# One load queue with the ids first, and high and low parts for the variance of tiles 0 to 5 and the output of tiles 0 to 4

### What does this kernel compute?

```python
h = concat(token_table[ids], cat_table[ids])            # 1024 x 256
x = layernorm(h)
Q, K = xpos(x @ W_Q), xpos(x @ W_K, downscale=True)      # rotation tables
V = x @ W_V
Y = (Q @ K.T * decay) @ V                                # causal, per head
Yn = (Y - mean_head(Y)) / sqrt(var_head(Y) + 1e-5) * gn_weight + gn_bias
h = h + (silu(x @ W_G) * Yn) @ W_O
x = layernorm(h)
q, s = int8_rows(x);  r, u = int8_columns(rhs)
out = h + (q @ r) * s * u
```

### Which lines change?

The weights of the projections and rotation table 0 move from ScalarE's DMA queue into SyncE's, behind the ids; the later tables wait for other gathers than before. The variance of tiles 0 to 5 and the output of tiles 0 to 4 are made from rounded high parts (copied by ScalarE) and low parts (subtracted by GpSimd). All tiles are now normalised on VectorE, and ScalarE makes every 1/std of the first norm. `WARM_UP` goes from 26 to 27, and the lists in `ORDER` are laid out anew for every engine but SyncE. The steps added to them are `square_high`, `round_ones`, `high_o` and `high_z` on ScalarE and `square_low`, `low_o` and `low_z` on GpSimd.

```diff
-WARM_UP = 26
+WARM_UP = 27
...
-NORM_ACT = (2, 3, 4, 5, 6, 7)
+NORM_ACT = ()
...
-FAST1 = 2
+FAST1 = 5
+VAR_SPLIT = (0, 1, 2, 3, 4, 5)
+OUT_SPLIT = (0, 1, 2, 3, 4)
...
             sp.dma_start(ids_sb[:, :], ids).then_inc(loaded_ids, 16)
-            sp.wait_ge(gathered[1], 16)
+            sp.dma_start(wqk_sb[:, :, :], w_qk).then_inc(loaded_qk, 16)
+            sp.dma_start(wv_sb[:, :, :], w_v).then_inc(loaded_v, 16)
+            sp.wait_ge(gathered[0], 16)
+            load_rot(0)
+            sp.dma_start(wg_sb[:, :, :], w_g).then_inc(loaded_g, 16)
+            sp.wait_ge(gathered[2], 16)
             load_rot(1)
             sp.dma_start(cols_sb[:, :], cols).then_inc(loaded_cols, 16)
-            sp.wait_ge(gathered[4], 16)
+            sp.wait_ge(gathered[5], 16)
             load_rot(2)
...
+            def square_low(t):
+                after(y2_hi_done, 1 + VAR_SPLIT.index(t))
+                after(var_done, t - RING + 1)
+                nc.gpsimd.tensor_tensor(y2_lo[:, t % RING, :], y2[:, t % RING, :], y2_hi[:, t % RING, :].bitcast(F32),
+                                        ALU.subtract).then_inc(y2_lo_done, 1)
+
+            def low_o(_):
+                pool.wait_ge(high_o_done, 1)
+                nc.gpsimd.tensor_tensor(wo_lo[:, :, :], wo_sb[:, :, :], wo_hi[:, :, :].bitcast(F32), ALU.subtract)\
+                  .then_inc(low_o_done, 1)
+
+            def low_z(t):
+                after(z_hi_done, 1 + OUT_SPLIT.index(t))
+                after(out_done, t - RING + 1)
+                nc.gpsimd.tensor_tensor(z_lo[:, t % RING, :, :], zT[:, t % RING, :, :],
+                                        z_hi[:, t % RING, :, :].bitcast(F32), ALU.subtract).then_inc(z_lo_done, 1)
...
             def variance(t):
-                after(loaded_cols, 16)
-                pe.wait_ge(y2_done, t + 1)
-                pe.matmul(ps_var(t), cols_sb[:, 2 * HG:], y2[:, t % RING, :], start=True, stop=True).then_inc(var_done, 1)
+                if t in VAR_SPLIT:
+                    after(ones_rounded, 1)
+                    pe.wait_ge(y2_lo_done, 1 + VAR_SPLIT.index(t))
+                    pe.matmul(ps_var(t), ones_r[:, :], y2_hi[:, t % RING, :], start=True, stop=False)
+                    ins = pe.matmul(ps_var(t), ones_r[:, :], y2_lo[:, t % RING, :], start=False, stop=True)
+                else:
+                    after(loaded_cols, 16)
+                    pe.wait_ge(y2_done, t + 1)
+                    ins = pe.matmul(ps_var(t), cols_sb[:, 2 * HG:], y2[:, t % RING, :], start=True, stop=True)
+                ins.then_inc(var_done, 1)
 
             def output(t):
-                after(wo_centred, 1)
                 bank_t_read()
-                pe.wait_ge(z_done, t + 1)
-                for k in range(KC):
-                    ins = pe.matmul(ps_out, zT[:, t % RING, k, :], wo_sb[:, k, :], start=(k == 0), stop=(k == KC - 1))
+                if t in OUT_SPLIT:
+                    after(low_o_done, 1)
+                    pe.wait_ge(z_lo_done, 1 + OUT_SPLIT.index(t))
+                    for n, (z, w) in enumerate(((z_hi, wo_hi), (z_hi, wo_lo), (z_lo, wo_hi))):
+                        for k in range(KC):
+                            ins = pe.matmul(ps_out, z[:, t % RING, k, :], w[:, k, :],
+                                            start=(n + k == 0), stop=(n == 2 and k == KC - 1))
+                else:
+                    after(wo_centred, 1)
+                    pe.wait_ge(z_done, t + 1)
+                    for k in range(KC):
+                        ins = pe.matmul(ps_out, zT[:, t % RING, k, :], wo_sb[:, k, :], start=(k == 0), stop=(k == KC - 1))
                 ins.then_inc(out_done, 1)
...
+            def square_high(t):
+                act.wait_ge(y2_done, t + 1)
+                after(var_done, t - RING + 1)
+                nc.scalar.copy(y2_hi[:, t % RING, :], y2[:, t % RING, :]).then_inc(y2_hi_done, 1)
...
+            def high_z(t):
+                act.wait_ge(z_done, t + 1)
+                after(out_done, t - RING + 1)
+                nc.scalar.copy(z_hi[:, t % RING, :, :], zT[:, t % RING, :, :]).then_inc(z_hi_done, 1)
...
-            act.dma_start(wqk_sb[:, :, :], w_qk).then_inc(loaded_qk, 16)
-            act.dma_start(wv_sb[:, :, :], w_v).then_inc(loaded_v, 16)
-            act.dma_start(rot_sb[:, 0, :], rot_t[:, 0, :]).then_inc(loaded_rot[0], 16)
-            act.dma_start(wg_sb[:, :, :], w_g).then_inc(loaded_g, 16)
             nc.scalar.preload_act_table_set("abs_reciprocal_sqrt_and_small")
```

More of the change, by code:

```diff
@@ L45 @@
     "tensor": """
[L46 to L55, removed]
@@ L56 @@
-        project_qk_rest 7  transpose_q 0  output 1  ffn 0  recall 3  recall 4  update 4  retain 3  retain 4
-        update 5  variance 3  transpose_q 1  transpose_qk 6  variance 4  ffn 1  transpose_qk 7  scores 5  recall 5
-        recall 6  scores 6  output 2  scores 7  update 6  retain 5  retain 6  variance 5  output 3  variance 6
+        transpose_x 0  project_qk 0  project_qk_low 0  project_qk_rest 0  transpose_x 1  project_qk 1
+        project_qk_low 1  gate_product 0  project_qk_rest 1  transpose_qk 0  project_v 0  transpose_x 2  update 0
@@ new lines @@
+        project_v 1  project_qk 2  transpose_x 3  project_v 2  project_qk_low 2  project_qk_rest 2  project_v 3
+        transpose_x 4  transpose_qk 1  project_qk 3  project_qk_low 3  project_qk_rest 3  gate_product 1
+        transpose_qk 2  gate_product 2  project_qk 4  scores 0  project_qk_low 4  project_qk_rest 4  gate_product 3
+        project_v 4  transpose_x 5  update 1  retain 0  project_qk 5  project_qk_low 5  return_rhs 0  transpose_x 6
+        gate_product 4  project_qk_rest 5  project_v 5  transpose_x 7  gate_product 5  project_v 6  transpose_qk 3
@@ new lines @@
+        gate_product 6  project_v 7  gate_product 7  variance 0  transpose_qk 4  scores 1  project_qk 6
+        project_qk_low 6  project_qk_rest 6  scores 2  recall 1  recall 2  update 2  retain 1  update 3  retain 2
+        scores 3  project_qk 7  transpose_qk 5  variance 1  project_qk_low 7  project_qk_rest 7  variance 2
+        output 0  scores 4  recall 3  update 4  retain 3  update 5  recall 4  transpose_qk 6  transpose_q 0
+        retain 4  update 6  ffn 0  transpose_qk 7  scores 5  variance 3  output 1  scores 6  variance 4  output 2
@@ L59 @@
+        scores 7  recall 5  recall 6  retain 5  retain 6  transpose_q 1  output 3  ffn 1  variance 5  variance 6
         transpose_q 2  output 4  ffn 2  recall 7  retain 7  output 5  transpose_q 3  variance 7  ffn 3  output 6
-        transpose_q 4  transpose_q 5  ffn 4  output 7  transpose_q 6  ffn 5  ffn 6  transpose_q 7  ffn 7""",
+        transpose_q 4  transpose_q 5  ffn 4  output 7  ffn 5  transpose_q 6  ffn 6  transpose_q 7  ffn 7""",
     "vector": """
-        split_qk 0  stats1 0  mean_v 0  aggregate1 0  stats1 1  mean_v2 0  aggregate1 1  normalise1 0  centre_v 0
@@ L63 @@
[L63 to L76, removed]
-    "scalar": """
[L78 to L89, removed]
@@ L90 @@
-    "gpsimd": """
[L91 to L98, removed]
+        stats1 0  aggregate1 0  split_qk 0  normalise1 0  stats1 1  split_qk 1  split_low 0  aggregate1 1  mean_v 0
@@ new lines @@
+        normalise1 1  mean_v2 0  rotate 0  split_low 1  centre_v 0  stats1 2  stats1 3  aggregate1 2  aggregate1 3
+        split_v 0  normalise1 2  rotate 1  normalise1 3  stats1 4  split_low 2  stats1 5  aggregate1 4  stats1 6
+        aggregate1 5  stats1 7  add_state 0  split_low 3  aggregate1 6  normalise1 4  aggregate1 7  rotate 2
+        rotate 3  split_low 4  normalise1 5  quantise_rhs 0  copy_masked 0  rotate 4  normalise1 6  centre_o 0
+        add_state 1  split_low 5  split_low 6  normalise1 7  rotate 5  split_low 7  copy_masked 1  scale_y 0
@@ new lines @@
+        rotate 6  copy_masked 2  add_state 2  add_state 3  gate_y 0  copy_masked 3  scale_y 1  rotate 7  residual 0
+        scale_y 2  row_maximum 0  row_scale 0  add_state 4  copy_masked 4  add_state 5  row_inverse 0  gate_y 1
+        gate_y 2  add_state 6  dequantise 0  copy_masked 5  residual 1  scale_y 3  copy_masked 6  row_maximum 1
+        residual 2  scale_y 4  gate_y 3  row_scale 1  row_maximum 2  row_inverse 1  copy_masked 7  row_scale 2
+        gate_y 4  row_inverse 2  residual 3  dequantise 1  scale_y 5  row_maximum 3  scale_y 6  row_scale 3
@@ new lines @@
+        residual 4  row_inverse 3  gate_y 5  dequantise 2  row_maximum 4  gate_y 6  residual 5  row_scale 4
+        row_maximum 5  row_inverse 4  row_scale 5  dequantise 3  row_inverse 5  scale_y 7  residual 6  row_maximum 6
+        gate_y 7  row_scale 6  dequantise 4  row_inverse 6  residual 7  dequantise 5  row_maximum 7  row_scale 7
+        row_inverse 7  dequantise 6  dequantise 7  add_result 7""",
+    "scalar": """
+        high_of_qk 0  rstd1 0  split_high 0  rstd1 1  high_of_g 0  split_high 1  high_of_v 0  rstd1 2  copy_qk 0
```

(68 more changed lines are left out.)

### What does the profiler show before the change?

How to read it: one execution, slowest core, us unless ns; L and a number is a source line. 1 busy time by engine, 2 the same in 40 slices (tenths; PEclk the granted TensorE clock), 3 DMA queues, 4 the chain that set the end, 5 groups by cost and what they waited for, 6 DMA issues and landing times.

```text
span 86.7 us, 2168 instructions; the slowest of 8 cores (84.7 to 86.7 us)
## 1 busy us (share of the span) xinstructions
PE 74.0 (85%) x810; PEld 57.9 (67%) x810; DVE 50.3 (58%) x132; ACT 45.2 (52%) x113; POOL 48.4 (56%) x82
## 2 busy tenths in 40 slices
PE   4999518998699999999999999999999999956420
PEld 4999406877579799897677675858676767533100
DVE  0003298489687797610164748693566797986440
ACT  0513019322783739583966273917565775796210
POOL 4057778178765123050435494679399757199810
PEclk9999995699999999999999999999999999999855
DMA  0789478737699800000000000001020000101231
GB/s 0 205 235 253 155 160 236 165 136 166 165 222 269 329 9 0 0 8 0 0 0 4 8 0 0 0 8 60 4 68 0 8 0 0 60 0 60 77 104 60
DMA packets 3833, 7.01 MB, mean 81 GB/s; under 512 B 624, under 2 KB 2032, under 8 KB 3824
## 3 DMA queue, kind: packets, MB, share of 16 engines
q1 hardware_dynamic: 2864, 4.40, 16.7%
q10 hardware_dynamic: 576, 1.44, 6.1%
q0 software_dynamic: 384, 1.05, 5.4%
HBM read 5.84 MB, written 1.05 MB: 79 GB/s over the span
## 4 chain that ended last, share of the span: by engine, by line
PE 41%; DVE 18%; issue 13%; POOL 11%; DMA 11%; ACT 3%; DVEq 0%; POOLq 0%
DMA h<-in_table,ids_sb 6%; PE bank_s L668 6%; DMA ids_sb<-in_ids 5%; POOL ya L400 4%; PE bank_s L657 4%; PE bank_s L697 4%; PE bank_t L676 4%; DVE deq L580 3%; PE bank_y L726 3%; PE bank_qk L642 3%; PE bank_qk L637 3%; POOL sT L389 3%; PE bank_qk L647 3%; PE bank_y L719 3%; DVE rot_sin L521 2%
## 5 line engine op out<-in xcount | busy, mean ns | idle before, releaser
L384 POOL TENSOR_TENSOR qk_rot<-rot_cos,rot_sin 128x512 f32<-128x512 f32 x8 | 10.4, 1302 | 9.0 <-DVE rot_sin L521 9.0
L350 POOL DMA_INDIRECT h<-in_table,ids_sb x8 | 8.2, 1029 | 5.6 <-DMA ids_sb<-in_ids 3.4
L400 POOL TENSOR_SCALAR ya<-yn,cols_sb 128x128 f32<-128x128 f32 x16 | 7.5, 478 | 6.5 <-DVE yn L545 6.5
L389 POOL TENSOR_SCALAR_AFFINE_SELECT sT<-sT 128x768 f32<-128x768 f32 x8 | 6.9, 863 | 6.1 <-ACT sT L844 6.1
L765 PE MATMUL bank_t<-zeros 128*128 128x128 f32 x52 | 8.7, 348 | 1.1 <-DVE zeros L588 1.1
L765 PEld LDWEIGHTS bank_t<-zeros 128*128 128x128 f32 x52 | 8.5, 261 | 1.1 <-DVE zeros L588 1.1
L733 PE MATMUL bank_t<-wo_sb,zT 128*128 128x257 f32 x32 | 8.6, 391 | 0.0
L844 ACT COPY sT<-bank_s 128x768 f32<-128x768 f32 x8 | 6.4, 796 | 4.3 <-PE bank_s L697 4.3
L520 DVE TENSOR_TENSOR rot_cos<-bank_qk,rot_sb 128x512 f32<-128x512 f32 x8 | 5.5, 688 | 3.9 <-issue 2.9
L528 DVE TENSOR_TENSOR sT<-bank_s,upper 128x256 f32<-128x256 f32 x8 | 3.4, 422 | 6.6 <-PE bank_s L697 6.5
L637 PE MATMUL bank_qk<-wqk_hi,xT_hi 128*128 128x512 f32 x16 | 6.1, 463 | 0.9 <-issue 0.5
(11 more groups left out here) (95 smaller groups left out, 180.2 us busy)
## 6 DMA issues: line engine op xcount, KB each, us to landing
rot_sb<-in_rot_t SPq DMA_DIRECT2D x7, 384.0 KB, 7.1
out<-h SPq DMA_DIRECT2D x8, 128.0 KB, 1.7
wqk_sb<-in_w_qk ACTq DMA_DIRECT2D x1, 512.0 KB, 5.4
rot_sb<-in_rot_t ACTq DMA_DIRECT2D x1, 384.0 KB
wv_sb<-in_w_v ACTq DMA_DIRECT2D x1, 256.0 KB
wg_sb<-in_w_g ACTq DMA_DIRECT2D x1, 256.0 KB
wo_sb<-in_w_o SPq DMA_DIRECT2D x1, 256.0 KB, 5.3
rhs_sb<-in_rhs SPq DMA_DIRECT2D x1, 256.0 KB, 6.2
```

Of the source, the lines that this page charges most:

```text
L350: pool.indirect_dma_start(h0[:, t, 0:D], None, table, bass.IndirectOffsetOnAxis(ap=ids_sb[:, t:t + 1], axis=0))\
L384: nc.gpsimd.tensor_tensor(qk_rot[:, t % DEEP, :], rot_cos[:, t % RING, :], rot_sin[:, t % RING, :], ALU.add).then_inc(rot_added, 1)
L389: nc.gpsimd.affine_select(out=sT[:, t % RING, 0:ACT_BANKS, :, :], in_=sT[:, t % RING, 0:ACT_BANKS, :, :], compare_op=ALU.is_ge, fill=0.0, ...
L400: ins = nc.gpsimd.tensor_scalar(ya[:, t % RING, half], yn[:, t % RING, half], cols_sb[:, g:g + 1], cols_sb[:, HG + g:HG + g + 1], ALU.mult ...
```

### How fast was the old version?

| what | value |
|---|---|
| time, median of 3 runs | 88.42 us (88.38 to 91.41) |
| the profiled execution's own time | 88.61 us |
| its span, slowest core | 86.7 us |
| TensorE (PE) busy | 74.0 us, 85% of the span |
| VectorE (DVE), ScalarE (ACT), GpSimd (POOL) busy | 50.3, 45.2, 48.4 us |
| GpSimd busy, 40 to 48, 48 to 56, 56 to 64, 64 to 72 us | 3.18, 5.25, 6.08, 6.37 us |
| plain fp32 output product (L733), 4 passes a tile | 32 in all, mean 391 ns each |
| plain fp32 variance product (L726), 2 passes a tile | 16 in all, mean 405 ns each |
| read from HBM, written | 5.84 MB, 1.05 MB |

### What did the forecast say?

TensorE was taken to bound the kernel from about 26 to 72 us, after waits for data. From 88.4 us, 1.8 (loads 1.5, normalisation 0.3) and 1.6 (half of the products' 3.2) gave 85.0 us, range 82.6 to 88.0.

### What happened to the run time?

Run time went down by 1.5%.

| | before | after |
|---|---|---|
| median of 20 executions each | 89.81 us | 88.30 us |
| ratio, 95% interval | | 0.985 (0.980 to 0.989) |
| the profiled execution's own time | 88.61 us | 86.79 us |
| its span, slowest core | 86.7 us | 85.0 us |
| its span, fastest core | 84.7 us | 81.6 us |

The change saves about 1.4 us, 1.5%. The forecast was 3.4 us, 3.8%. (The ratio, like the ratios further down, compares undisturbed executions alone, seven of the new kernel with a median of 87.21 us; the medians of the table are over all of them.)

What follows compares the result with a forecast made beforehand.

Steps and rivals of the forecast that it cites:

- the normalisation: Before 26 us: normalising tiles 2 to 7 on VectorE without a shift step saves 0.3 us.
- The front: Before 26 us: ids ahead of the weights in one queue land in 2.2 us for 4.12, saving 1.9 us.
- net 1.5 us: The front's 1.9 us, less what later gathers and tables lose by needing the same bandwidth until 30 us.
- The middle: TensorE, 26 to 72 us: five outputs made from parts save 1.4 us and six variances 1.8 us, together 3.2 us.
- The price on GpSimd: Eleven subtractions and a weight split add 9.4 us to GpSimd; half of the 3.2 us is lost to waits.
- strongest way to the slow side: GpSimd bounds from 48 us on, its 9.4 us exceeding idle time by about 5 us: 90.4 us; chance of slower 0.10.

### Why was the prediction wrong?

The main cause first. The change gains 1.4 us, and the rounded products are the part without which nothing of it is left: they save 1.2 us in the later stretch of the kernel (53.2 us for 54.4 us with the same lists and plain products), and with plain products the new kernel ran at 1.013 of the old one (0.990 to 1.036). The new order of the loads adds 0.4 to 1.1 us: with the loads put back as they were, the new kernel ran at 0.990 of the old one (0.983 to 0.996; the medians of the compared executions, 88.57 and 88.81 us, give 0.997), and with the new loads at 0.985. Together these are 1.6 to 2.3 us, beside 1.4 us measured; the rest went into the new lists and the normalisation. The forecast of 3.4 us had 1.5 us for the loads, 1.6 us for the products and 0.3 us for the normalisation.

**The front.** The prediction took 1.9 us for ids that no longer travel beside the weights, gave 0.4 us back for later tables, and booked 1.5 us. The first part was right: the ids landed in 2.4 us for 4.1 (2.2 was taken), and the first transpose moved from 11.8 to 9.4 us, 0.6 us of it by VectorE's new list. The step that failed is "net 1.5 us", which took the gain of one milestone on one core for the gain of the slowest of eight. Tile 1 needs the table of tile 0 as well, and that table is now asked for only when the first gather has landed. Where it and the gate's weights land early, tile 1 starts at 13.5 us and the core ends at 81.6 us; where they land 2 us later, it starts at 15.8 us, TensorE has idled 3.3 us, is granted 0.50 and 0.66 of its clock in the next two stretches of 2 us, and the core ends at 85.0 us. Against the new kernel with the loads put back, the typical core gained 1.9 to 2.0 us; the slowest gained 1.45 us in the executions that the ratios compare and 0.3 us over all. No order tried makes both early: with table and gate weights sent right behind the other weights, the rows of the first tile were used at 10.7 us for 7.7 (median) and the ratio to the kernel before was 1.007 for 0.985; with the gate's part moved behind tile 1's on ScalarE, the table was the next wait.

The Trainium skill, "DMA: Bandwidth & Descriptors", section "Issuing engines are not separate DMA queues", says that transfers started by SyncE, ScalarE and GpSimd run on the same 16 DMA engines and interleave. The traces agree: the gathers start from GpSimd and the tables from SyncE, and yet 640 KB of table and weights issued ahead of the first gather made its rows 3 us late (10.7 us for 7.7).

**The middle.** The prediction took 0.63 and 0.99 us for a plain variance and output and 0.24 and 0.71 us for those with parts, 3.2 us in all. From start to start on one core, six variances take 2.66 us plain and 1.81 us with parts, and five outputs 4.66 and 4.13 us: 1.4 us in all, so this term was more than double. Two sizes were off. One is that a plain variance was counted at some 0.54 us each, from pieces of 0.63 and 0.43 us in the chain, where the six take 0.44 us on average and those with parts 0.30 us, not 0.24. The other is that the price of six projections in a row, 0.71 us, was put on six products that come after another shape and take 0.83 us.

The Trainium skill, "FP8 and Floating Point Precision", section "TensorE Precision Notes", says that a true fp32 product takes four passes through the array. The trace agrees in the plain output: 0.97 us for two products, against 0.25 us for two rounded ones of the same size.

**The price on GpSimd.** The prediction added 9.4 us to GpSimd, and booked half of the 3.2 us as given back to waits for it; its strongest way to the slow side made GpSimd the bound. GpSimd did fill up, 23.8 of 24 us from 48 to 72 us. But with its eleven subtractions cut to 8 columns, and GpSimd down to 17.6 us, the later stretch shortened by 0.2 us only. GpSimd was full and not the bound; its work fitted into idle time it had before the products needed it. The prediction's path to 90.4 us had a wrong sum as well: before the change GpSimd was busy 17.7 of the 24 us from 48 to 72 us, so 9.4 us exceed its idle time of 6.3 us there by 3.1 us, not by 5. The net of this part, 1.6 us, came near the measured 1.2 us by luck, because two errors met: the saving was too large by 1.8 us, and the price of 1.6 us was some 0.2 us.

**The order and the normalisation.** The prediction booked 0.3 us for the normalisation and nothing for the new lists. This step failed too, as far as is known: neither was run by itself, but with the old loads the split and they together gained only 0.25 to 0.9 us (0.997 and 0.990), beside the 1.2 us of the split. So they gave nothing, and by this difference cost 0.3 to 0.9 us. Part of that can be seen. With the old loads TensorE idles 1.0 to 2.1 us ahead of tile 1's first projection on every core, at most 0.3 us in the kernel before, which does tile 0's value product in this place, and the mean granted clock is 0.949 for 0.954. That this idle time is what the new lists cost is argued, not shown. How much each of the two costs stays open.

### What carries over to other kernels?

When the time is that of the slowest of many cores, follow a gain to the point where all inputs of the next step are there, and on every core: a gain on the first arrival that widens the spread of the later ones is only in part a gain. Read the cost of a short group on a pipelined engine from start to start between the same neighbours, and for every tile: the variance looked at first saved 0.20 us here, and the six on average 0.14 us. And before a full helper engine is named the bound, take its work away: this one was busy 99% of the time and held up 0.2 us.

### What did the runs show of the hardware?

- A 4 KB load of ids issued in the same moment as a 512 KB load from another engine's queue took 4.1 us to land; issued ahead of it in the same queue, 2.4 us (slowest core of each kernel; over the cores the first gather starts at 4.5 and 3.3 us).
- The spans of the eight cores lie 2.25 us apart (median of the executions that the ratios compare) in the kernel before, 3.35 us in the new kernel with the loads as before, 3.4 us in the new kernel, and 2.1 us where table 0 and the gate's weights went ahead of the first gather. How far cores with the same program drift apart changes with the order of a few loads.
- In the new kernel TensorE came out of 1.6 us of idle time at 2.4 GHz (core 2) and out of 3.3 us at 1.2 GHz (core 7).
- GpSimd's subtraction of 128x256 took 740 ns, and of 128x8 still 203 ns.
- The first rounded product of a variance takes 0.22 us to the next start, the second 0.12 us, at the same size (60.24, 60.46, 60.58 us above). Why is open.
- ScalarE stood still for 2.2 to 4.0 us after the last input of its next step was there, on four cores of one kernel (the loads alone changed). The trace names another core or an unknown queue; nothing here explains it.
